# A gain and an offset folded into the weights of the next layer, and two residual sums made a stage earlier

## The chip, the cores and the metric

The kernel runs on one core of one Trainium2 chip. The core has four engines that compute: TensorE (PE in the profile, its weight loads apart as PEld), VectorE (DVE), ScalarE (ACT) and GpSimd (POOL). A fifth one, SyncE (SP), issues most of the transfers. The engines run their own lists of instructions and wait for one another on semaphores. The metric is the time of one execution on the device in microseconds (us): the median of three runs before the change is 5024.07 us (5019.69 to 5032.23).

## The reference

A graph with 12500 nodes of 128 features and 200000 edges, sorted by target node. Two layers, each with a residual and a norm:

```python
x = _layernorm(x + conv(x, ...), axis=-1)            # layer 0: edge convolution; its result is called x1 in the kernel
# layer 1, with x = the result of layer 0
attn = out.reshape(n, C) @ Wo + bo                   # out: softmax attention over the incoming edges
x1 = _layernorm(x + attn, g1, b1)                    # first norm of the last stage (y1 in the kernel)
ffn = jax.nn.gelu(x1 @ Wf1 + bf1) @ Wf2 + bf2
y  = _layernorm(x1 + ffn, g2, b2)                    # second norm (y2)
x  = _layernorm(x + y, axis=-1)                      # third norm, the output
```

`_layernorm(x, g, b)` is (x - mean) * rsqrt(var + eps) * g + b over the 128 features. g1, b1, g2, b2, bo, bf1 and bf2 are inputs with arbitrary values.

## The kernel before

The nodes lie in 100 blocks of 128 rows (one row to a partition), and the dense stages take them in 25 chunks of 4 blocks, so that most instructions there work on 128 partitions x 512 numbers. The program is a row of stages with a barrier between them: tables, edge convolution (to about 2186 us), `finish_convolution` (2189 to 2410 us, called the middle stage here), edge attention (to about 4530 us), `chain_sums`, and `finish_attention` (from 4601 us, the last stage).

Every engine's program is written by hand as a function `step(i, u)`, which `rounds` unrolls at both ends and loops in between. `at_chunk(i, u, k)` gives the chunk that lies k ahead of the step's own, so one step works on several chunks in different phases. Nothing else orders the work: an engine executes its step from top to bottom, and `until(engine, semaphore, value)` makes it wait.

Middle stage, for chunk c: SP loads the sums of the convolution (`own`, L910) and the input rows (L912). PE turns them (L1030) and multiplies them (L1037). DVE adds the residual (L971), takes the statistics (L975, L979), POOL makes 1/sqrt (L936, L938), and DVE normalises into `x1` (L986). PE turns `x1` (L1045) and multiplies it with the weights of queries, values and keys (L1050), ACT moves the products out of PSUM (L1017), and DVE scales the keys and takes products (L951 to L957) for the chunk before. ACT copies `x1` into a tensor of all nodes, `g.x1` (L1012), which stays on the chip. SP stores `qv` (L916) and the keys (L920).

Last stage, in the step of chunk s: 

- PE: turns the weighted sums of chunk s+1 (`f_ps_a`, L1859), turns y1 of chunk s (`f_ps_y`, L1867), multiplies with Wo for s+1 (`f_ps_o`, L1875), and does both layers of the FFN for s (`f_ps_h`, L1882, and `f_ps_r`, L1889).
- ACT: moves the turned tiles out (L1811, L1817), four Gelus (L1825) with the second norm of chunk s-1 put between them (L1800 on `f_y`), the first norm of s+1 (L1800 on `f_y`), one Exp for s+3 (L1841), the third norm of s-1 (L1800 on `f_res`).
- DVE, in this order: `second_input` of s-1 (L1709 and statistics), `joins` of s+2 (L1718 to L1730), `first_input` of s+1 (L1752 and statistics), `third_input` of s-1 (L1739, L1743 and statistics), `weighs` of s+3 (L1764 to L1771), and `first_norm` of s+1, which waits for the first norm that ACT makes in the same step, multiplies it by g1 (L1778) and adds b1 (L1779).
- POOL: `root` for the three norms (L1659 to L1664), then three sums of 128x512: x1 + bo (L1675), x1 + b2 (L1680) and y1 + bf2 (L1685). Row `n` of `vecs` is, from 0: bo, bf2, g1, b1, g2, b2.
- SP: loads for s+3, the store of the output for s-1.

## Time and profile before

| what | value |
|---|---|
| runs before | 5019.69, 5024.07, 5032.23 us |
| the profiled execution | 5021.57 us, span of its core 5019.9 us |
| granted TensorE clock over the span | 0.889 of full speed |
| busy share | PE 72%, PEld 56%, DVE 79%, ACT 50%, POOL 69% |
| middle stage | about 2189 to 2410 us |
| last stage | about 4601 to 5020 us |

The span is the time from the first to the last recorded instruction. A busy share is a mean over stages that have different limits: in the edge stages POOL issues gathers, while the two dense stages have their own pace. The change touches only the two dense stages, so the rows below come from them.

### The profile page before, as it was taken

The numbers are of one execution on the slowest core, as the hardware profiler recorded it, in microseconds if no ns is written. First come the engines' busy times: TensorE is split into PE (matmuls) and PEld (weight loads), VectorE is DVE, ScalarE is ACT, GpSimd is POOL, SyncE is SP. The second block draws the span as 40 slices with busy tenths as digits, with TensorE's granted clock in tenths as the row PEclk, the third lists the DMA queues.
The fourth block names the chain that finished last, engine by engine and source line by source line (L and its number), as shares of the span: only waits on it lengthen the run. The fifth ranks groups of instructions, "written<-read, shape, count | busy, mean of one in ns | idle before, by whom it ended". The sixth has DMA issues, their size and how long they took to land. (4 is left out here: it accounts for less than half of the span.)

```text
span 5019.9 us, 104718 instructions
## 1 busy us (share of the span) xinstructions
PE 3605.8 (72%) x17661; PEld 2816.2 (56%) x17661; DVE 3945.2 (79%) x10092; ACT 2522.2 (50%) x6113; POOL 3479.0 (69%) x3821
## 2 busy tenths in 40 slices
PE   6777777777777777767676677667766776663887
PEld 4555555555555555545465566566656665552665
DVE  4899999998989989966577777777777777773886
ACT  4444444444444444435455555555555555542776
POOL 3777777777777777731577777777777777762666
PEclk8899989999989999989788888888888888886999
DMA  6665555555555555556687777777777777762221
GB/s 197 198 205 175 165 160 160 162 164 158 162 160 163 160 161 162 162 166 194 183 231 228 222 228 227 229 223 228 230 225 226 228 228 224 227 203 69 67 75 46
DMA packets 1040006, 914.04 MB, mean 182 GB/s; under 512 B 147571, under 2 KB 956199, under 8 KB 1039951
## 3 DMA queue, kind: packets, MB, share of 16 engines
q0 software_dynamic: 134992, 334.41, 24.7%
q10 hardware_dynamic: 439632, 340.91, 20.7%
q1 hardware_dynamic: 465327, 238.13, 16.6%
q8 instruction: 17, 0.28, 0.0%
q14 instruction: 38, 0.31, 0.0%
HBM read 516.21 MB, written 396.77 MB: 182 GB/s over the span
## 5 line engine op out<-in xcount | busy, mean ns | idle before, releaser
L612 POOL DMA_INDIRECT c_x<-table_f,c_idx x1664 | 1570.2, 944 | 558.8 <-issue 472.9
L1196 POOL DMA_INDIRECT e_qv<-table_qv,e_idx x1664 | 1575.4, 947 | 527.5 <-issue 474.8
L779 PE MATMUL c_ps_s<-c_msg,c_hot 128*128 128x256 f32 x3328 | 926.9, 427 | 498.1 <-DVEq L729 451.4
L779 PEld LDWEIGHTS c_ps_s<-c_msg,c_hot 128*128 128x128 f32 x3328 | 655.1, 207 | 745.5 <-DVE c_out L739 605.0
L1392 PE MATMUL e_ps_o<-e_rhs,e_hot 128*128 128x144 f32 x3328 | 639.3, 331 | 425.9 <-DVE e_out L1280 266.2
L1280 DVE SCALAR_TENSOR_TENSOR e_out<-e_out,same_block,e_ps_o 128x144 f32<-128x144 f32 x1664 | 604.8, 363 | 363.6 <-DMA table_sums<-e_out 177.1
L739 DVE SCALAR_TENSOR_TENSOR c_out<-c_out,same_block,c_ps_s 128x256 f32<-128x256 f32 x1664 | 788.9, 474 | 37.2 <-DMA table_sums<-c_out 36.4
L1392 PEld LDWEIGHTS e_ps_o<-e_rhs,e_hot 128*128 128x128 f32 x3328 | 508.8, 214 | 546.6 <-DVE e_out L1280 482.4
L624 ACT ACTIVATE c_hid<-c_ps_h 128x256 f32<-128x256 f32 x416 | 159.5, 383 | 1095.6 <-PE c_ps_h L759 1063.6
L1209 ACT ACTIVATE e_apart<-column,rel 128x128 f32<-128x128 f32 x1664 | 531.4, 390 | 97.2 <-issue 52.3
L1373 PE MATMUL e_ps_k<-e_keys,e_hot_t 128*128 128x128 f32 x3328 | 550.3, 320 | 2.6 <-DVE e_prod L1302 2.0
L631 ACT ACTIVATE c_apart<-column,rel 128x128 f32<-128x128 f32 x1664 | 526.1, 390 | 0.0
L1373 PEld LDWEIGHTS e_ps_k<-e_keys,e_hot_t 128*128 128x128 f32 x3328 | 518.9, 237 | 3.6 <-issue 3.6
L768 PE MATMUL c_ps_w<-w_mix,c_hid 128*128 128x256 f32 x1664 | 466.3, 406 | 0.9 <-ACT c_hid L624 0.9
L1223 ACT ACTIVATE e_hot_t<-e_ps_t 128x512 f32<-128x512 f32 x416 | 247.4, 595 | 390.2 <-PE e_ps_t L1362 370.2
L768 PEld LDWEIGHTS c_ps_w<-w_mix,c_hid 128*128 128x128 f32 x1664 | 348.1, 209 | 60.4 <-ACT c_hid L624 2.4
L1302 DVE TENSOR_TENSOR e_prod<-e_ps_k,e_qv 128x512 f32<-128x512 f32 x416 | 285.7, 687 | 111.4 <-DMA e_qv<-table_qv,e_idx 105.5
L1362 PE MATMUL e_ps_t<-ident,e_hot 128*128 128x128 f32 x1664 | 321.3, 326 | 58.5 <-ACT e_hot L1215 47.5
L703 DVE TENSOR_TENSOR c_vy<-c_x,c_ps_v 128x384 f32<-128x384 f32 x416 | 230.6, 554 | 132.3 <-DVE c_msg L726 62.1
L637 ACT ACTIVATE c_hot<-c_apart,one 128x512 f32<-128x512 f32 x416 | 300.3, 722 | 40.8 <-ACT c_apart L631 8.5
L1215 ACT ACTIVATE e_hot<-e_apart,e_one 128x512 f32<-128x512 f32 x416 | 300.3, 722 | 13.9
L759 PE MATMUL c_ps_h<-c_attr,w_hidden 16*128 16x256 f32 x832 | 296.0, 435 | 11.2 <-DMA c_attr<-in_attr 11.2
(239 smaller groups left out, 4889.6 us busy)
## 6 DMA issues: line engine op xcount, KB each, us to landing
table_sums<-c_out ACTq DMA_DIRECT2D x416, 512.0 KB
table_sums<-e_out ACTq DMA_DIRECT2D x416, 288.0 KB
e_keys<-table_k SPq DMA_DIRECT2D x1664, 64.0 KB
c_attr<-in_attr SPq DMA_DIRECT2D x1664, 4.0 KB
c_x<-table_f,c_idx POOLq DMA_INDIRECT x1664
e_qv<-table_qv,e_idx POOLq DMA_INDIRECT x1664
table_resets<-reset SPq DMA_DIRECT2D x8, 1664.0 KB
e_reset<-table_resets SPq DMA_DIRECT2D x104, 128.0 KB
```

Source lines behind the costliest of these rows:

```text
L612: gp.indirect_dma_start(x_src[:, u % 4, k, :], None, g.f0, bass.IndirectOffsetOnAxis(ap=idx[:, h, c:c + 1], axis=0)).then_inc(gathered[u % ...
L631: last = nc.scalar.activation(apart[:, b, k, :], g.column[:, :], ACT.Abs, bias=g.rel[:, bass.ds(j * QT + k, 1)], scale=-1.0)
L637: nc.scalar.activation(hot[:, b, :, :], apart[:, b, :, :], ACT.Relu, bias=g.one[:, 0:1], scale=-1.0).then_inc(hot_ok, 1)
L739: v.scalar_tensor_tensor(out[:, b, k, :], before, g.same_block[:, bass.ds(j * QT + k, 1)], ps_s[b][k // 2][:, W0 * (k % 2):W0 * (k % 2) + ...
L768: last = nc.tensor.matmul(ps_w[u % 2][:, 2 * pair:2 * pair + 2, :], hid[:, u % 2, P * pair:P * pair + P], g.w_mix[:, :, :], start=True, st ...
L779: last = nc.tensor.matmul(ps_s[u % 2][k // 2][:, W0 * (k % 2):W0 * (k % 2) + W0], hot[:, u % 2, k, :], msg[:, u % 2, k, :], start=True, st ...
L1196: gp.indirect_dma_start(qv[:, h, c, :], None, g.qv, bass.IndirectOffsetOnAxis(ap=idx[:, h, c:c + 1], axis=0)).then_inc(gathered[h][q], 16)
L1209: last = nc.scalar.activation(apart[:, u % 2, k, :], g.column[:, :], ACT.Abs, bias=g.rel[:, bass.ds(j * QT + k, 1)], scale=-1.0)
L1280: v.scalar_tensor_tensor(out[:, b, k, :], before, g.same_block[:, bass.ds(j * QT + k, 1)], ps_o[m][:, W1 * (k % 2):W1 * (k % 2) + W1], ALU ...
L1362: last = nc.tensor.transpose(ps_t[u % 2][:, k, :], hot[:, h, QT * q + k, :], g.ident[:, :])
L1373: last = nc.tensor.matmul(ps_k[u % 2][:, k, :], hot_t[:, u % 2, k, :], keys[:, h, QT * q + k, :], start=True, stop=True)
L1392: last = nc.tensor.matmul(ps_o[m][:, W1 * (k % 2):W1 * (k % 2) + W1], hot[:, h, QT * q + k, :], rhs[:, h, QT * q + k, :], start=True, stop ...
```

## The change

The first norm of the last stage is used in two places. For the FFN, (n * g1 + b1) @ Wf1 + bf1 equals n @ (g1 * Wf1) + (b1 @ Wf1 + bf1), n being the normalised rows. The new kernel makes the scaled weights and the new bias once, on the chip, at the start of the stage (`folded`), and PE turns y1 without a gain. For the residual, y1 * g1 + (bf2 + b1) is still made: the multiplication on DVE in a new function `gain`, one chunk later than `first_norm` stood, and the sum on POOL. The sums x1 + bo and x1 + b2 move to the middle stage: DVE makes the first, which stays on the chip in the place of `g.x1`; POOL makes the second, SP stores it to memory and loads it again in the last stage. The copy of ACT (L1012) goes. `vecs` is loaded at the start of the middle stage instead of the last.

```diff
 # middle stage: SP
+                    until(sp, x1_kept, c + 1, passed)
+                    sp.dma_start(rows(g.x1_b2, c), x1_b2[:, b, :, :]).then_inc(rest_out[b], 16)
+            sp.dma_start(g.vecs[:, :, :], a["vecs"].unsqueeze(0).broadcast_to([P, 6, C])).then_inc(vec_in, 16)
             sp.dma_start(chain_row[:, :], g.chain_row.unsqueeze(0).broadcast_to([P, S])).then_inc(row_in, 16)
 # middle stage: POOL, behind 1/sqrt
+                    until(gp, x1_ok, c + 1, passed)
+                    until(gp, rest_out[b], 16 * pair, passed)
+                    gp.tensor_tensor(x1_b2[:, b, :, :], x1[:, b, :, :], vec(5),
+                                     ALU.add).then_inc(x1_kept, 1)
 # middle stage: DVE, end of finish
                 until(v, x1_kept, c - 1)
+                until(v, x1_bo_ok, c - 1)
...
                 last.then_inc(x1_ok, 1)
+                until(v, x1_ok, c + 1)
+                v.tensor_tensor(g.x1_bo[:, bass.ds(c * CH, CH), :], x1[:, b, :, :], vec(0), ALU.add).then_inc(x1_bo_ok, 1)
 # middle stage: ACT
-                    nc.scalar.activation(g.x1[:, bass.ds(c * CH, CH), :], x1[:, b, :, :], ACT.Copy).then_inc(x1_kept, 1)
 # last stage: SP
-            sp.dma_start(vecs[:, :, :], a["vecs"].unsqueeze(0).broadcast_to([P, 6, C])).then_inc(w_in, 16)
+            sp.dma_start(scale1[:, :], a["scale1"]).then_inc(w_in, 16)
...
+                c, pair, b, there = at_chunk(i, u, 1)
+                if there:
+                    until(sp, stats_ok[2], c - 1, passed)
+                    sp.dma_start(x1_b2[:, b, :, :], rows(g.x1_b2, c)).then_inc(rest_ok[b], 16)
 # last stage: POOL
             def step(i, u):
                 root(1, i, u, -1)
                 root(0, i, u, 1)
+                c, pair, b, there = at_chunk(i, u, 0)
+                if there:
+                    until(gp, y1_g_ok, c + 1, passed)
+                    gp.tensor_tensor(y1_bf[:, b, :, :], y1_bf[:, b, :, :], vec(1), ALU.add).then_inc(y1_bf_ok, 1)
                 root(2, i, u, -1)
-                    gp.tensor_tensor(x1_bo[:, b, :, :], x1_of(c), vec(0), ALU.add).then_inc(x1_bo_ok, 1)
-                    gp.tensor_tensor(x1_b2[:, b, :, :], x1_of(c), vec(5), ALU.add).then_inc(x1_b2_ok, 1)
-                    gp.tensor_tensor(y1_bf[:, b, :, :], y1[:, b, :, :], vec(1), ALU.add).then_inc(y1_bf_ok, 1)
 # last stage: DVE
-            def first_norm(i, u):
-                c, pair, b, there = at_chunk(i, u, 1)
-                    v.wait_ge(y1_in, c + 1)
-                    normed[0](v.tensor_tensor(y1_v, y1_v, vec(2), ALU.mult))
-                    v.tensor_tensor(y1_v, y1_v, vec(3), ALU.add).then_inc(y1_ok, 1)
+            def gain(i, u):
+                c, pair, b, there = at_chunk(i, u, 0)
+                if there:
+                    until(v, y1_in, c + 1)
+                    until(v, stats_ok[1], c - 1)
+                    v.tensor_tensor(y1_bf[:, b, :, :], y1[:, b, :, :], vec(2), ALU.mult).then_inc(y1_g_ok, 1)
             def step(i, u):
                 second_input(i, u)
                 joins(i, u)
                 first_input(i, u)
+                gain(i, u)
                 third_input(i, u)
                 weighs(i, u)
-                first_norm(i, u)
             v.wait_ge(w_in, 80)
+            v.tensor_tensor(vecs[:, 1, :], vecs[:, 1, :], vecs[:, 3, :], ALU.add).then_inc(folded, 1)
+            v.wait_ge(offset_ok, 1)
+            v.tensor_tensor(bf1[:, :], bf1[:, :], ps_y[:, 0, 0:HID_STEPS], ALU.add).then_inc(folded, 1)
+            v.tensor_scalar(wf1[:, :], wf1[:, :], scale1[:, 0:1], None, ALU.mult).then_inc(folded, 1)
 # last stage: PE
+            for n in range(HID_STEPS):
+                one = nc.tensor.matmul(ps_y[:, 0, n:n + 1], wf1[:, P * n:P * n + P], scale1[:, 1:2], start=True,
+                                       stop=True)
+            one.then_inc(offset_ok, 1)
+            pe.wait_ge(folded, 3)
...
-                    pe.wait_ge(y1_ok, c + 1)
+                    pe.wait_ge(y1_in, c + 1)
```

Where the instructions stand now. The list of DVE in the last stage, before the change, from the statistics of `first_input` to the next `second_input` (`f_none` to `f_part` is the set of `weighs`; of that set the first two rows are shown in each list):

```order
L1739 TENSOR_TENSOR f_y<-f_y,f_vecs 128x512
L1743 TENSOR_TENSOR f_pre<-f_y,f_x_b 128x512
L1696 BN_STATS f_raw<-f_pre 128x6 x4
L1700 BN_AGGR f_stat<-f_raw 128x2 x4
L1764 TENSOR_SCALAR f_none<-f_own 128x32
L1766 TENSOR_TENSOR f_none<-f_none,f_own 128x32
...
L1778 TENSOR_TENSOR f_y<-f_y,f_vecs 128x512
L1779 TENSOR_TENSOR f_y<-f_y,f_vecs 128x512
```

The same stretch of DVE after the change, with the new line numbers (L1790 is `gain`, L1752 and L1756 are `third_input`):

```order
L1790 TENSOR_TENSOR f_y_bf<-f_y,vecs 128x512
L1752 TENSOR_TENSOR f_y<-f_y,vecs 128x512
L1756 TENSOR_TENSOR f_pre<-f_y,f_x_b 128x512
L1709 BN_STATS f_raw<-f_pre 128x6 x4
L1713 BN_AGGR f_stat<-f_raw 128x2 x4
L1776 TENSOR_SCALAR f_none<-f_own 128x32
L1778 TENSOR_TENSOR f_none<-f_none,f_own 128x32
```

Two instructions at the end of the step are gone and one stands ahead of `third_input`. The list of POOL in the same loop, before the change, from the second `root` of a step to its end:

```order
L1659 TENSOR_SCALAR f_shift<-f_stat 128x4
L1660 TENSOR_SCALAR f_var<-f_stat 128x4
L1662 TENSOR_TENSOR f_rstd<-f_var,f_half 128x4
L1664 TENSOR_TENSOR f_shift<-f_shift,f_rstd 128x4
L1675 ISA
L1675 TENSOR_TENSOR f_x_bo<-x_all,f_vecs 128x512
L1680 ISA
L1680 TENSOR_TENSOR f_x_b<-x_all,f_vecs 128x512
L1685 TENSOR_TENSOR f_y_bf<-f_y,f_vecs 128x512
```

And after the change, from the sum that is left to the end of the step:

```order
L1697 TENSOR_TENSOR f_y_bf<-f_y_bf,vecs 128x512
L1683 TENSOR_SCALAR f_shift<-f_stat 128x4
L1684 TENSOR_SCALAR f_var<-f_stat 128x4
L1686 TENSOR_TENSOR f_rstd<-f_var,f_half 128x4
L1688 TENSOR_TENSOR f_shift<-f_shift,f_rstd 128x4
```

One sum of three is left, and it stands ahead of the third `root` instead of behind it. On SP, in the loop of the middle stage, a store now stands between the two that were there (after the change, from the load of the input rows to the next loads; `table_x_b` is the stored sum):

```order
L917 DMA d_x<-in_x_rows 128x4x128
L921 ISA
L921 DMA table_qv<-d_qvk 128x4x256
L923 ISA
L923 DMA table_x_b<-d_x_b 128x4x128
L927 DMA table_k<-d_keys 128x4x128
```

Every step's loads of the next chunks stand behind these three stores.

## Rows read from the trace of the kernel before

**Rows 1.** Stages: stretch, us; busy us of PE, PEld, DVE, ACT, POOL; clock, DMA share, GB/s

```profile
2200.00:2400.00 200.00, 156.58 (x872) 114.39 (x871) 128.17 (x471) 99.25 (x192) 31.64 (x50) 0.99 0.58 181
4650.00:4955.00 305.00, 255.90 (x1535) 190.02 (x1535) 267.12 (x930) 224.50 (x425) 212.11 (x303) 0.96 0.27 73
```

**Rows 2.** Timeline, `second_input` of chunks 0 and 21: start us, us, engine, line

```profile
4643.02 0.68 DVE L1709 TENSOR_TENSOR f_pre<-f_ps_r,f_y_bf 128x512 f32<-128x512 f32 x1
...
4959.98 0.68 DVE L1709 TENSOR_TENSOR f_pre<-f_ps_r,f_y_bf 128x512 f32<-128x512 f32 x1
```

**Rows 3.** Timeline of the last stage, DVE and POOL, a little over one step

```profile
4786.48 0.66 DVE L1739 TENSOR_TENSOR f_y<-f_y,f_vecs 128x512 f32<-128x512 f32 x1
4789.22 0.16 DVE L1764 TENSOR_SCALAR f_none<-f_own 128x32 f32<-128x32 f32 x1
4789.35 0.20 POOL L1664 TENSOR_TENSOR f_shift<-f_shift,f_rstd 128x4 f32<-128x4 f32 x1 [0.18 <-DVE f_stat L1700]
4791.41 0.69 DVE L1778 TENSOR_TENSOR f_y<-f_y,f_vecs 128x512 f32<-128x512 f32 x1 [0.76 <-ACT f_y L1800]
4792.12 1.27 POOL L1675 TENSOR_TENSOR f_x_bo<-x_all,f_vecs 128x512 f32<-128x512 f32 x1
4793.85 0.68 DVE L1709 TENSOR_TENSOR f_pre<-f_ps_r,f_y_bf 128x512 f32<-128x512 f32 x1
...
4801.18 0.38 DVE L1700 BATCH_NORM_AGGREGATE f_stat<-f_raw 128x2 f32<-128x6 f32 x4 [0.15 <-DVE f_raw L1696]
4801.47 0.66 DVE L1739 TENSOR_TENSOR f_y<-f_y,f_vecs 128x512 f32<-128x512 f32 x1
```

**Rows 4.** The instructions of L1779 and of L1718: ns min/median/max

```profile
L1779 DVE TENSOR_TENSOR f_y<-f_y,f_vecs x25: 692/1796/1803, 4630.0 to 4985.4; 128x512 f32<-128x512 f32 x25
...
L1718 DVE TENSOR_TENSOR f_den<-f_own,f_part x25: 158/452/622, 4612.2 to 4962.0; 128x32 f32<-128x32 f32 x25
```

**Rows 5.** Timeline of the last stage, PE and ACT, in the same step

```profile
4786.90 3.84 PE L1889 MATMUL f_ps_r<-f_wf,f_hid 128*128 128x128 f32 x32 [0.79 <-ACT f_hid L1825]
4790.58 2.84 PE L1859 MATMUL f_ps_a<-ident,f_acc 128*128 128x128 f32 x24
4793.99 0.66 PE L1867 MATMUL f_ps_y<-ident,f_y 128*128 128x128 f32 x4 [0.57 <-DVE f_y L1779]
4794.35 0.58 ACT L1811 ACTIVATE f_acc_t<-f_ps_a 128x512 f32<-128x512 f32 x1
4794.98 1.16 PE L1875 MATMUL f_ps_o<-f_wo,f_acc_t 128*128 128x128 f32 x8 [0.34 <-ACT f_acc_t L1811]
4797.04 0.69 ACT L1825 ACTIVATE f_hid<-f_ps_h,f_bf 128x512 f32<-128x512 f32 x1 [0.33 <-PE f_ps_h L1882]
4799.07 0.88 ACT L1800 ACTIVATE f_y<-f_pre,f_shift,f_rstd 128x128 f32<-128x128 f32 x2 [1.34 <-POOL f_shift L1664]
...
4801.19 1.24 ACT L1825 ACTIVATE f_hid<-f_ps_h,f_bf 128x512 f32<-128x512 f32 x2
```

**Rows 6.** Timeline of the middle stage in the steady state

```profile
2290.64 0.38 DVE L979 BATCH_NORM_AGGREGATE d_stat<-d_raw 128x2 f32<-128x6 f32 x4 [0.15 <-DVE d_raw L975]
2291.63 1.04 POOL L938 TENSOR_TENSOR d_rstd<-d_var,d_half 128x4 f32<-128x4 f32 x1 [0.18 <-POOL d_var L936]
2293.18 0.43 DVE L951 TENSOR_SCALAR d_keys<-d_qvk 128x512 f32<-128x512 f32 x1 [2.16 <-ACT d_qvk L1017]
```

**Rows 7.** Timeline of the middle stage, SP's stores, the loads behind them, and their use

```profile
2293.30 0.41 SPq L916 DMA_DIRECT2D table_qv<-d_qvk  x1
2293.98 0.40 SPq L920 DMA_DIRECT2D table_k<-d_keys  x1
2295.58 2.11 SPq L910 DMA_DIRECT2D d_own<-table_sums  x4
...
2300.43 1.04 PE L1030 MATMUL d_ps_t<-ident,d_own 128*128 128x128 f32 x8
```

**Rows 8.** Timeline, first `weighs` of the last stage

```profile
4610.37 0.18 DVE L1764 TENSOR_SCALAR f_none<-f_own 128x32 f32<-128x32 f32 x1 [34.40 <-DMA f_chain<-table_chains]
```

More of the change, by code:

```diff
@@ L891, in finish_convolution @@
         x1_kept = sem("d_x1_kept")
+        x1_bo_ok = sem("d_x1_bo")
+        vec_in = sem("d_vec_in")
+        rest_out = [sem(f"d_rest_out{i}") for i in range(2)]
         qv_out = [sem(f"d_qv_out{i}") for i in range(2)]
@@ L896, in finish_convolution @@
         block = ctx.enter_context(nc.Block())
+        vec = lambda n: g.vecs[:, n:n + 1, :].broadcast_to([P, CH, C])
         rows = lambda t, c: t[0:NP, :].rearrange("(h p) w -> p h w", p=P)[:, bass.ds(c * CH, CH), :]
@@ L1554, in finish_attention @@
         bf1 = sb("f_bf1", [P, FF // P])
-        vecs = sb("f_vecs", [P, 6, C])
+        vecs = g.vecs
+        scale1 = sb("f_scale1", [P, 2])
         own = sb("f_own", [P, 2, CH, W1])
@@ L1610, in finish_attention @@
         stored = sem("f_stored")
+        rest_ok = [sem(f"f_rest_in{i}") for i in range(2)]
         join = sem("f_join")
@@ L1669, in step @@
                 root(0, i, u, 1)
[L1670 to L1675 removed]
                 c, pair, b, there = at_chunk(i, u, 0)
                 if there:
[L1679 to L1685 removed]
+                    until(gp, y1_g_ok, c + 1, passed)
+                    gp.tensor_tensor(y1_bf[:, b, :, :], y1_bf[:, b, :, :], vec(1), ALU.add).then_inc(y1_bf_ok, 1)
+                root(2, i, u, -1)
             rounds(gp, step, first, last, 3)
@@ L1741, in third_input @@
                     until(v, res_ok, c)
-                    until(v, x1_b2_ok, c + 1)
+                    until(v, rest_ok[b], 16 * (pair + 1))
                     normed[2](v.tensor_tensor(pre[2][:, :, :], y2[:, :, :], x1_b2[:, b, :, :], ALU.add))
@@ L1938, in program @@
             edge_convolution(nc, g, a)
-        g.x1 = sb("x1_all", [P, NB, C])
+        g.x1_bo = sb("x1_bo", [P, NB, C])
+        g.vecs = sb("vecs", [P, 6, C])
         finish_convolution(nc, g, a)
@@ L1970, in layout @@
         "vecs": np.stack([w("L1_gnn_" + k) for k in ("bo", "bf2", "g1", "b1", "g2", "b2")]),
+        "scale1": np.stack([w("L1_gnn_g1"), w("L1_gnn_b1")], axis=1),
     }
```

34 lines of the change are left out of this document (14 added, 20 removed).

## The prediction

> **What bounds the kernel now.** I read the table of stages first, then two starts of the same instruction far apart for the pace, then the timeline of one step, once for DVE and POOL and once for PE and ACT. The change reaches two stages only. In the last stage DVE is busy 267.12 of 305 us, PE 255.90 by modelled ends, ACT 224.50, POOL 212.11, and the DMA share is 0.27, so the pace is set by DVE or by a ring of waits and not by transfers [rows 1]. The pace is (4959.98 - 4643.02) / 21 = 15.09 us per chunk [rows 2].
>
> In one step the reader is to see that DVE hardly rests [rows 3]. From `second_input` (4793.85) to `third_input` (4801.47) are 7.62 us, from `third_input` (4786.48) to `weighs` (4789.22) 2.74, from there to L1778 (4791.41) 2.19, of which 0.76 are a wait for ACT's norm, and from L1778 to the next `second_input` 2.44: 14.99 us, the pace. The 2.44 are two multiplications or sums of which the second took 1.80 in the middle (median 1796 ns) though it can do with 692 ns [rows 4]: in the step shown, L1675 of POOL ran from 4792.12 to 4793.39, and DVE got done only behind it. L1718 shows the same (452 ns against 158).
>
> PE and ACT wait inside this step: PE 0.57 for L1779, ACT 1.34 for POOL's root, which hangs on DVE's late `second_input` [rows 5]. So DVE is the bound, with PE and ACT as a second ring close under it.
>
> **The last stage, part by part.** DVE loses L1779, and L1778 becomes `gain`, which stands in the middle of the step and asks for a norm that ACT made a step earlier, so it does not wait. Removed per chunk: 2.44 + 0.76 = 3.20. Added: one multiplication of two tiles, 0.65 (692 ns, the next one starting a little before its end). Removed besides: 0.29 at L1718, since POOL's sum no longer stands at the end of the step. DVE's own work is then 7.62 - 0.29 + 0.65 + 2.74 + 1.43 = 12.15 us.
>
> POOL keeps one sum of 1.27 us. It stands behind the second `root`. Before, this root was done 3.07 us behind the start of L1739, that is behind the statistics of `first_input` (4786.48 to 4789.55) [rows 3]. After the change it starts from the same statistics, so the sum runs from 3.07 to 4.34 behind them. DVE comes to `weighs` 0.65 + 2.74 = 3.39 behind them and meets the sum, as L1779 met L1675: it waits up to 0.95. DVE's ring is 12.15 + 0.95 = 13.1 us. If the two miss each other it is 12.15; if the sum falls on `third_input` as well it is at most 12.15 + 1.27 = 13.4.
>
> The second ring is PE and ACT [rows 5]. Second layer to the turn of the sums: 4786.90 to 4790.58, 3.68. That turn 2.84, then ACT's copy and PE's start on Wo, 4794.35 to 4794.98, 0.63: 3.47. (PE's turn of y1, 0.66, runs beside the copy once it needn't wait for DVE.) To the first Gelu: 4794.98 to 4797.04, 2.06. First Gelu to the next second layer: 4797.04 to 4799.07 less the 1.34 of waiting, 0.69, then 4799.07 to the end of the last Gelu at 4802.43, 3.36, and 0.05 to start. The sum is 3.68 + 3.47 + 2.06 + 4.10 = 13.3 us. Does something put a wait into this ring again? The 1.34 came since `second_input` started 3.11 us behind the end of the second layer (4790.74 to 4793.85). With DVE at 13.1 it starts right behind it, and the root comes some 1.8 us earlier than ACT wants it. The third root now stands behind the sum and is ready about 6.4 us behind the statistics, while ACT comes to the third norm only behind Exp, which waits for the end of `weighs` at 5.8; it then has 1.65 us of norm to do, and some 0.4 us are left before the copy of the next turned sums. That is the narrowest place.
>
> So the pace goes from 15.09 to 13.3, by PE and ACT, with DVE 0.2 below. Chunks 0 to 22 have the steady pace, 22 distances: 22 x 1.79 = 39.4 us. The last two chunks are paced by PE and ACT already: 0. While the stage fills, chunk 0 also loses L1778 and L1779 from its path to PE, 2 x 0.69 = 1.4.
>
> Start of the stage: DVE waits for the first transfers until 4610.37 [rows 8]. 384 KB of `vecs` no longer stand ahead of them, at the middle stage's 181 GB/s [rows 1] up to 2.1 us. Against that stand 8 bytes a partition of `scale1` and the folding: 4 small products, two small sums and a scaling of 128x512 (0.43 us by L951, [rows 6]), which no row shows together; below the cover they cost nothing, and with PE in a cold start I give them 2 us behind the weights. Between -2 and +2 I take -0.5. The load of x1 + b2 is one transfer of 256 KB per chunk, issued a step ahead, at a DMA share of 0.27: nothing.
>
> **The middle stage.** DVE gets 0.15 us of wait on its own result and a sum of 0.69, 0.84 in all, right ahead of the next residual. The stage's pace is 8.1 us, and DVE waits 2.16 in it for ACT before L951 [rows 6]: the sum fits in there. POOL's root then ends at 2292.67 + 0.84 = 2293.5; the normalisation that needs it starts at 2293.18 + 1.99 = 2295.17 by the distance to the end of three instructions (0.43, 0.69, 0.69 and gaps). ACT's copy L1012 went beside PE's work, so its removal gives 0.
>
> POOL's sum of 1.27 starts from the same signal as DVE's. If POOL is first, DVE's costs 1.27 more, 2.11 in all, still below 2.16. The Trainium skill (SBUF — State Buffer, section Who interferes with whom) has it that the port pair which VectorE and GpSimd share belongs to whoever issues first, for the whole instruction. By that rule the worse order would be 2.11 and the better 0.84, and the sum stays; the 1796 ns of L1779 behind a POOL sum of 1.27 us agree with it [rows 3, 4].
>
> SP gets a store between its two others. A store moves what is behind it by 0.68 (2293.30 to 2293.98), and its 256 KB need another 0.7 to 1.4 us of the engines. The loads behind are issued by 2297.69, and PE uses them at 2300.43, 2.74 us later [rows 7]. How much of this is slack no row tells; a late load costs at most what it is late, and half of it while the loads run two chunks ahead. I take +1 us for the 25 chunks, bounds 0 and 25 x 0.7 = 17. At the start `vecs` now stands ahead of the row table and the first loads: +0.4 (its issue) to +2.1 (384 KB at 181 GB/s), I take +1.5.
>
> **Sum.** -39.4 - 1.4 - 0.5 + 1.0 + 1.5 = -38.8 us. The profiled execution took 5021.57 us, so 4982.8; the median of the three runs is 2.5 higher, so 4985.3. I forecast 4985.
>
> **Rivals.**
>
> Port contention paces the last stage. For it: POOL's sum always meets DVE. If it meets `third_input` (when ACT's second norm is late) and the roots' small instructions meet the rest, 13.9 us instead of 13.3: 22 x 0.6 = 13 us less gain, 4998. Against it: the root ahead of the sum needs about 3 us, so the sum can hardly fall on `third_input`.
>
> The middle stage slips by its loads. Each chunk 0.4 to 0.8 us longer, 10 to 20 us: 4995 to 5005. For it: the DMA share there is 0.58 already and gets a sixth more bytes; against it the 2.74 us.
>
> The same place on the other side: the loads had no slack at all, and a chunk pays the issue of 0.68 and the 256 KB at the mean rate, 1.45 us, in full. That is 2.13 x 25 = 53 us against a gain of 39.8 elsewhere: 5037, slower. It decides from 39.8 / 25 = 1.6 us per chunk. Against it: half of it is lost in the distance of two chunks, and PE shows no wait for these loads in the steady state.
>
> The pace of the last stage is held by something that the timeline doesn't show, as ACT's third norm pushed behind its place: then the 0.76 and the 0.57 come back elsewhere, pace 14.6 or more, 5012 to 5024.
>
> Better than forecast: the starts on PE overlap more than the rows show and the ring is 12.8 us: 22 x 0.5 = 11 us more, 4974.
>
> **Chances.** Forecast (4977 to 4993) 0.62; port contention 0.14; slip of the loads 0.10; held pace 0.05; slower by the loads 0.02; better 0.07. The range of 4971 to 5005 leaves out the held pace, the slower case and a little of each end. What can be told from no change in this kernel is about 0.3%, 15 us: faster means below 5009. All but the last two unfavourable cases lie there: faster 0.92, same 0.05, slower 0.03.
>
> **What would show it.** `second_input` of chunks 0 and 21 should lie about 280 us apart (316.96 now). DVE should have almost no wait at `gain`, and a first instruction of `weighs` stretched to about 1 us, or the one behind it. PE should no longer wait before it turns y1, and ACT's wait of 1.34 for the second root should be gone. In the middle stage L951's counterpart should keep its pace of 8.1 us with the wait before it down from 2.16 to about 1.3, and PE should show no DMA wait before it turns the sums. I am wrong if the distance of 21 chunks stays above 300 us, or if the middle stage grows by more than 5 us.

## The result, and the profile after

The changed kernel takes 4992.43 us (median of 4 runs, 4987.30 to 4995.86); the kernel before, on the same chip in the same measurement, 5026.12 us (median of 4 runs). The ratio is 0.9932, with a 95% interval of 0.9916 to 0.9948. That is 33.7 us less, against the 38.8 of the prediction, and inside its range. A second measurement of the same two kernels (it stands among the experiments) gave 4995.01 against 5023.46 us, 28.4 less, ratio 0.9946 (0.9933 to 0.9960).

The stage windows of the changed kernel, as [rows 1] has them of before (stretch, busy us of PE, PEld, DVE, ACT, POOL, then clock, DMA share and GB/s):

```profile
2200.00:2400.00 200.00, 155.38 (x853) 112.54 (x853) 139.04 (x471) 84.30 (x162) 67.68 (x71) 0.97 0.70 216
4650.00:4937.00 287.00, 252.49 (x1602) 186.98 (x1602) 253.26 (x941) 229.10 (x436) 157.96 (x271) 1.00 0.34 96
```

POOL lost 3 us of work a chunk in the last stage and got some 1.5 a chunk in the middle stage; DVE and PE are now equally busy in the last one (253 and 252 of 287 us). The pace comes from the same instruction as in [rows 2], `second_input` of chunks 0 and 21 in the changed kernel:

```profile
4651.08 0.69 DVE L1722 TENSOR_TENSOR f_pre<-f_ps_r,f_y_bf 128x512 f32<-128x512 f32 x1 [5.33 <-PE f_ps_r L1909]
...
4938.11 0.69 DVE L1722 TENSOR_TENSOR f_pre<-f_ps_r,f_y_bf 128x512 f32<-128x512 f32 x1 [0.28 <-DVE f_part L1783]
```

They are 287.03 us apart where they were 316.96 apart: 13.67 a chunk instead of 15.09, against 13.3 forecast. The steps are alternately 13.45 and 13.95 long.

One step of DVE and POOL of the changed kernel, the counterpart of [rows 3] (L1743 is the first product of `joins`, L1790 is `gain`, L1752 and L1756 `third_input`, L1776 the first instruction of `weighs`, L1697 the sum that POOL kept, L1686 its power; rows between them are left out):

```profile
4859.92 0.69 DVE L1743 TENSOR_TENSOR f_acc<-f_own,f_part 128x512 f32<-128x512 f32 x1 [0.23 <-DVE f_part L1737]
...
4863.80 0.66 DVE L1790 TENSOR_TENSOR f_y_bf<-f_y,vecs 128x512 f32<-128x512 f32 x1
4864.37 0.68 DVE L1752 TENSOR_TENSOR f_y<-f_y,vecs 128x512 f32<-128x512 f32 x1
4867.23 1.18 DVE L1776 TENSOR_SCALAR f_none<-f_own 128x32 f32<-128x32 f32 x1
4869.68 0.69 DVE L1722 TENSOR_TENSOR f_pre<-f_ps_r,f_y_bf 128x512 f32<-128x512 f32 x1
...
4883.62 0.69 DVE L1722 TENSOR_TENSOR f_pre<-f_ps_r,f_y_bf 128x512 f32<-128x512 f32 x1 [0.57 <-DVE f_part L1783]
...
4865.32 1.45 POOL L1686 TENSOR_TENSOR f_rstd<-f_var,f_half 128x4 f32<-128x4 f32 x1 [0.18 <-POOL f_var L1684]
4867.10 1.27 POOL L1697 TENSOR_TENSOR f_y_bf<-f_y_bf,vecs 128x512 f32<-128x512 f32 x1
4868.45 0.27 POOL L1683 TENSOR_SCALAR f_shift<-f_stat 128x4 f32<-128x4 f32 x1
4869.20 1.04 POOL L1686 TENSOR_TENSOR f_rstd<-f_var,f_half 128x4 f32<-128x4 f32 x1 [0.18 <-POOL f_var L1684]
```

The reader is to see three things. `gain` doesn't wait. The first instruction of `weighs` takes 1.18 us and is over 0.04 us behind POOL's sum (4868.37), as was foretold. And the root in front of the sum is slower than before: POOL's power took 1.45 us instead of 1.04, beside DVE's L1756 and its statistics. PE and ACT in the same two steps, the counterpart of [rows 5]:

```profile
4858.90 1.16 PE L1895 MATMUL f_ps_o<-f_wo,f_acc_t 128*128 128x128 f32 x8 [0.41 <-ACT f_acc_t L1826]
4864.95 3.84 PE L1909 MATMUL f_ps_r<-f_wf,f_hid 128*128 128x128 f32 x32 [0.79 <-ACT f_hid L1840]
4868.63 2.84 PE L1879 MATMUL f_ps_a<-ident,f_acc 128*128 128x128 f32 x24
4871.31 0.60 PE L1887 MATMUL f_ps_y<-ident,f_y 128*128 128x128 f32 x4
4872.89 1.16 PE L1895 MATMUL f_ps_o<-f_wo,f_acc_t 128*128 128x128 f32 x8 [0.98 <-ACT f_acc_t L1826]
...
4870.23 0.28 ACT L1856 ACTIVATE f_part<-f_part 128x96 f32<-128x96 f32 x1
4870.71 1.65 ACT L1815 ACTIVATE f_res<-f_pre,f_shift,f_rstd 128x128 f32<-128x128 f32 x4 [0.20 <-POOL f_shift L1688]
4872.26 0.57 ACT L1826 ACTIVATE f_acc_t<-f_ps_a 128x512 f32<-128x512 f32 x1
```

PE turns y1 (L1887) without a wait, and ACT's 1.34 before the second norm are gone. But the wait for the copied sums at L1895, 0.34 us in [rows 5], is 0.98 in one step and 0.41 in the next: the third norm (4870.71) keeps ACT until 4872.36, though PE had turned the sums by 4871.47.

By stages, from the two profiled executions. A stage is taken from its first load to the next stage's first load, the last one to the end of the span.

| part | before | after | change | forecast |
|---|---|---|---|---|
| everything ahead of the middle stage (not changed) | 2189.2 | 2196.4 | +7.2 | 0 |
| middle stage | 224.2 | 229.0 | +4.8 | +2.5 |
| edge attention and chain sums (not changed) | 2188.4 | 2186.0 | -2.4 | 0 |
| last stage, to the first `second_input` | 41.3 | 39.8 | -1.5 | -1.9 |
| its 21 chunks | 316.96 | 287.03 | -29.9 | -37.6 |
| chunk 21 to 22 | 14.9 | 12.9 | -2.0 | -1.8 |
| from there to the end | 45.0 | 43.0 | -2.0 | 0 |

The parts that changed give -30.6 us. The parts that didn't change differ by several us from run to run, over all runs here from 2189 to 2202 us ahead of the middle stage, so the experiments are judged by their stages first and by the whole time second. For the same reason it is chance that the whole time (-33.7) came nearer to the forecast than the stages that were forecast (-30.6).

### The profile page after: what moved, and what is told of

It reads as the page before. It is cut to its first block and busy times, and to the rows that moved or that the text cites. A ratio compares the mean times of both kernels' runs of the same rounds, so it can differ in the third digit from the quotient of the medians.

```text
span 4994.0 us, 104774 instructions
## 1 busy us (share of the span) xinstructions
PE 3571.0 (72%) x17669; PEld 2782.1 (56%) x17669; DVE 3926.5 (79%) x10095; ACT 2508.4 (50%) x6088; POOL 3448.1 (69%) x3796
## 5 line engine op out<-in xcount | busy, mean ns | idle before, releaser
L779 PE MATMUL c_ps_s<-c_msg,c_hot 128*128 128x256 f32 x3328 | 914.1, 422 | 521.4 <-DVEq L729 483.1
L1232 ACT ACTIVATE e_hot<-e_apart,e_one 128x512 f32<-128x512 f32 x416 | 300.3, 722 | 13.9
```

The lines of the kernel that those rows point to most:

```text
L779: last = nc.tensor.matmul(ps_s[u % 2][k // 2][:, W0 * (k % 2):W0 * (k % 2) + W0], hot[:, u % 2, k, :], msg[:, u % 2, k, :], start=True, st ...
```

## The experiments

Twelve runs followed, one of them the changed kernel again (after_again). "21 chunks" is the distance of `second_input` from chunk 0 to chunk 21; the last stage runs from its first load to the end.

| kernel | time, us | ratio to before (95%) | 21 chunks | last stage | middle stage |
|---|---|---|---|---|---|
| before | | 1 | 316.96 | 418.2 | 224.2 |
| changed, first profile | 4992.43 | 0.9932 (0.9916 to 0.9948) | 287.03 | 382.7 | 229.0 |
| sum_last | 5028.61 | 0.9995 (0.9986 to 1.0004) | 308.78 | 410.0 | 228.7 |
| copy_first | 5021.26 | 0.9981 (0.9972 to 0.9990) | 303.85 | 400.2 | 228.8 |
| fold_only | 5013.15 | 0.9969 (0.9956 to 0.9981) | 301.99 | 404.6 | 224.4 |
| sums_only | 5011.06 | 0.9961 (0.9948 to 0.9975) | 289.89 | 386.4 | 228.4 |
| no_sum | 4983.99 | 0.9930 (0.9917 to 0.9944) | 278.93 | 374.8 | 229.4 |
| gain_early | 4994.11 | 0.9953 (0.9939 to 0.9966) | 290.91 | 387.5 | 228.4 |
| gain_end | 4992.35 | 0.9945 (0.9931 to 0.9958) | 286.79 | 381.5 | 228.4 |
| pe_offset | 4988.47 | 0.9935 (0.9921 to 0.9948) | 282.98 | 378.3 | 228.2 |
| after_again | 4995.01 | 0.9946 (0.9933 to 0.9960) | 287.13 | 383.2 | 228.9 |
| no_gain | 4984.48 | 0.9924 (0.9911 to 0.9938) | 278.92 | 373.3 | 228.6 |
| vecs_late | 4989.59 | 0.9933 (0.9919 to 0.9946) | 287.18 | 382.0 | 225.0 |
| pe_off_vecs_late | 4986.98 | 0.9927 (0.9913 to 0.9941) | 282.99 | 379.9 | 225.6 |

The median of before was 5031.22 us in the first four, 5019.37 in the second and 5023.46 in the third: times of different groups are compared by their ratios.

### Which part of the change brought what: fold_only and sums_only

The first theory was the one of the trace: what is missing against 13.3 us a chunk is POOL's remaining sum, which stands in front of the third root. Two kernels split the change, two moved one thing in it. fold_only keeps the middle stage and ACT's copy of x1 as before and lets POOL make the offset sums in the last stage:

```diff
                 root(2, i, u, -1)
+                c, pair, b, there = at_chunk(i, u, 2)
+                if there:
+                    until(gp, stats_ok[0], c - 1, passed)
+                    gp.tensor_tensor(x1_bo[:, b, :, :], x1_of(c), vec(0), ALU.add).then_inc(x1_bo_ok, 1)
...
+                    gp.tensor_tensor(x1_b2[:, b, :, :], x1_of(c), vec(5), ALU.add).then_inc(x1_b2_ok, 1)
```

> Only the fold: the first norm's scale in the weights and in y1_bf as in the changed kernel, but x1 is copied by ScalarE in the middle stage as before, and GpSimd makes both offset sums (x1_bo, x1_b2) in the last stage, behind its third root. Theory (a sum on GpSimd costs VectorE about 0.5 to 0.9 us a chunk by the small instruction that it holds up, and VectorE's work of 12.15 us a chunk plus these blocks is what comes next): 21 chunks of second_input take 295 to 312 us (14.0 to 14.9 a chunk), between 317.0 of before and 287.0 of after; middle stage 224 us as before. Rival (the moved sums cost the last stage nothing, being on an engine with idle time, and the whole gain is the fold's): 285 to 290 us, and the run 3 to 5 us faster than the changed kernel, since the middle stage keeps its 224 us.

sums_only has the changed middle stage, and in the last one the old first norm:

```diff
-            def gain(i, u):
...
+            def first_norm(i, u):
...
+                    normed[0](v.tensor_tensor(y1_v, y1_v, vec(2), ALU.mult))
+                    v.tensor_tensor(y1_v, y1_v, vec(3), ALU.add).then_inc(y1_ok, 1)
```

> Only the moved sums: x1_bo kept and x1_b2 stored by the middle stage as in the changed kernel, the last stage with its own first norm (two instructions of VectorE, TensorE waits for both) and GpSimd's y1_bf as before. Theory (both parts take work off VectorE's step: the fold one instruction of 0.69 us and the wait at y1, the sums their blocks of about 0.5 to 0.9 us each): 21 chunks take 295 to 305 us (14.0 to 14.5), middle stage 229 us, so some 8 to 17 us under the kernel before. Rival (the first norm is the whole of the loss): 21 chunks stay at 312 to 317 us, and the run is no faster or up to 5 us slower than before.

Measured: fold_only 301.99 us for 21 chunks, which is 15.0 less than before, sums_only 289.89, 27.1 less, both together 29.9. The theory's numbers held for fold_only and were too timid for sums_only; neither rival did. In whole times they bring 0.31% and 0.39% and together 0.54 to 0.68%: sums_only also carries the longer middle stage, and in its profiled execution the stages that didn't change took 15.6 us more than in that of before.

Together the two parts bring much less than the sum of what they bring alone. POOL's y1_bf in sums_only shows a reason:

```profile
4855.47 1.27 POOL L1694 TENSOR_TENSOR f_y_bf<-f_y,vecs 128x512 f32<-128x512 f32 x1 [0.94 <-DVE f_y L1787]
4857.15 0.16 DVE L1727 TENSOR_TENSOR f_den<-f_own,f_part 128x32 f32<-128x32 f32 x1
```

There the sum runs beside `second_input` (4855.11, 0.68 us, which reads one of its two tiles from PSUM) and its statistics, and holds nothing: L1727 behind them takes 0.16 us in all of the 21 chunks. The fold takes an instruction of 0.69 us and a wait of 0.77 for the first norm off DVE's step, but moves this sum to where it holds `weighs` by 1.03 and 0.92 us.

fold_only's DVE and POOL, from its timeline, show what the two offset sums cost in the last stage:

```profile
4853.52 1.14 DVE L1724 TENSOR_TENSOR f_den<-f_den 128x32 f32<-128x32 f32 x1
4862.80 1.18 DVE L1768 TENSOR_SCALAR f_none<-f_own 128x32 f32<-128x32 f32 x1
4867.85 0.91 DVE L1722 TENSOR_TENSOR f_den<-f_own,f_part 128x32 f32<-128x32 f32 x1
...
4852.07 1.26 POOL L1684 TENSOR_TENSOR f_x_bo<-x_all,f_vecs 128x512 f32<-128x512 f32 x1
4853.30 1.32 POOL L1689 TENSOR_TENSOR f_x_b<-x_all,f_vecs 128x512 f32<-128x512 f32 x1
4862.67 1.27 POOL L1678 TENSOR_TENSOR f_y_bf<-f_y_bf,f_vecs 128x512 f32<-128x512 f32 x1
```

In each step two small instructions that take 0.15 to 0.21 us alone take 0.91 to 1.18, one beside the pair of offset sums (L1724 in one step, L1722 in the next), one beside y1_bf's (L1768). One held instruction more per step is 0.75 to 0.93 us; fold_only's step is 14.38 where the changed kernel's is 13.67.

### The sum behind the third root: sum_last

```diff
                 root(1, i, u, -1)
                 root(0, i, u, 1)
-                c, pair, b, there = at_chunk(i, u, 0)
-                if there: ... y1_bf's sum
                 root(2, i, u, -1)
+                c, pair, b, there = at_chunk(i, u, 0)
+                if there: ... y1_bf's sum
```

> The changed kernel with one move: GpSimd makes its sum y1_bf behind the third root instead of ahead of it. Theory (the ring GpSimd root, ScalarE third norm, ScalarE copy of the turned sums, TensorE output projection sets the pace of 13.67 us a chunk; the 1.27 us sum stands in that ring): the third norm starts about 1.3 us earlier, the matmul of the output projection no longer waits 0.4 to 1.0 us for the copy, and 21 chunks of second_input come down from 287.0 us to about 275 to 280 (13.1 to 13.3 a chunk), the run 7 to 12 us under the changed kernel, 0.991 of the kernel before. Rival (the changed kernel's pace is TensorE's own work and gelu, or VectorE's work with its blocks by GpSimd; the wait seen is slack that moves elsewhere): the wait at the output projection goes but appears at another place, 21 chunks stay at 285 to 289 us and the time within 3 us of the changed kernel.

Neither came: 308.78 us, 21.7 more than the changed kernel. I had not asked who waits for the moved sum. DVE's timeline in this kernel:

```profile
4898.60 0.69 DVE L1722 TENSOR_TENSOR f_pre<-f_ps_r,f_y_bf 128x512 f32<-128x512 f32 x1 [2.29 <-POOL f_y_bf L1698]
4913.36 0.69 DVE L1722 TENSOR_TENSOR f_pre<-f_ps_r,f_y_bf 128x512 f32<-128x512 f32 x1 [2.32 <-POOL f_y_bf L1698]
```

`second_input` of the next step needs the sum, and the sum now hangs on the third root, which hangs on DVE's own statistics. The run decides nothing about the theory; it shows that the sum has to be ready within the 1.4 us that DVE needs here from the end of those statistics (4894.9) to the end of `weighs` (4896.3).

### The copy ahead of the third norm: copy_first

```diff
                     nc.scalar.activation(acc_t[:, :, :], ps_a[:, :, :], ACT.Copy).then_inc(acc_t_ok, 1)
+                c, pair, b, there = at_chunk(i, u, -2)
+                if there: ... third norm, no more at the end of the step
                 c, pair, b, there = at_chunk(i, u, 0)
```

> The changed kernel with one move on ScalarE alone: the third norm of a chunk stands behind the copy of the next turned sums, GpSimd's order as it is. Theory (the ring through the third norm sets the pace): the copy no longer waits for the third root, the output projection's wait of 0.4 to 1.0 us goes, 21 chunks take 275 to 280 us instead of 287.0. The norm then delays the copy of the turned y1 at most by a part of its 1.93 us, since TensorE turns y1 behind the sums. Rival (pace set by TensorE's and ScalarE's work, whatever the order): the 1.93 us of the norm now lie between the two copies, the wait moves to the first matmul of the hidden layer, and 21 chunks take 287 us or up to 1.3 us a chunk more (up to 314).

The rival's mechanism came, with 303.85 us. PE in this kernel:

```profile
4861.50 1.16 PE L1895 MATMUL f_ps_o<-f_wo,f_acc_t 128*128 128x128 f32 x8 [0.31 <-ACT f_acc_t L1826]
4863.59 3.05 PE L1902 MATMUL f_ps_h<-f_y_t,f_wf 128*128 128x512 f32 x6 [0.93 <-ACT f_y_t L1836]
```

The wait at L1895 fell to 0.31, and one of 0.93 appeared behind it: the norm's 1.63 us now keep the copy of y1 back. An engine's work moved out of one gap of a ring (engines that wait for one another in a circle, once around in a chunk) stood in the next one.

### What the sum costs: no_sum and no_gain

The cleanest question is what the stage does without the sum.

```diff
-                    gp.tensor_tensor(y1_bf[:, b, :, :], y1_bf[:, b, :, :], vec(1), ALU.add).then_inc(y1_bf_ok, 1)
...
-                    until(v, y1_bf_ok, c + 1)
+                    until(v, y1_g_ok, c + 1)
```

> The changed kernel without GpSimd's sum y1_bf: the offset b1+bf2 is left out of the residual (nothing else is), so the time tells the whole price of that sum. Theory (each step's third root begins 1.1 us late because the sum stands in front of it on GpSimd, and the small mask instruction of VectorE beside it takes 1.07 to 1.18 us instead of 0.15): third norm and copy of the turned sums come early enough, the output projection's wait of 0.41 and 0.98 us goes, and 21 chunks take 271 to 278 us instead of 287.0 (12.9 to 13.2 a chunk). Rival (what is left of the pace is TensorE's work with its waits for gelu and for the copies, whatever GpSimd does): 21 chunks stay at 282 to 287 us.

278.93 us, 13.28 a chunk. That is 1 us above the theory's range and 3 us under the rival's. PE's steps without the sum:

```profile
4847.52 1.16 PE L1891 MATMUL f_ps_o<-f_wo,f_acc_t 128*128 128x128 f32 x8 [0.25 <-ACT f_acc_t L1822]
4853.57 3.84 PE L1905 MATMUL f_ps_r<-f_wf,f_hid 128*128 128x128 f32 x32 [0.79 <-ACT f_hid L1836]
4857.24 2.84 PE L1875 MATMUL f_ps_a<-ident,f_acc 128*128 128x128 f32 x24
4860.83 1.16 PE L1891 MATMUL f_ps_o<-f_wo,f_acc_t 128*128 128x128 f32 x8 [0.31 <-ACT f_acc_t L1822]
```

The waits at the copied sums are 0.25 and 0.31 us instead of 0.41 and 0.98; the two kinds of step are alike (13.26 and 13.31). In one step of two DVE's rows now name PE ahead of `second_input`, with 0.65 us. The sum therefore cost 13.67 - 13.28 = 0.39 us a chunk, 8.1 us in 21 chunks. Whether 13.28 is PE's and ACT's ring or DVE's own work is asked by taking more from DVE:

```diff
-                gain(i, u)
...
-                    normed[1](v.tensor_tensor(pre[1][:, :, :], ps_r[:, 0:CH, :], y1_bf[:, b, :, :], ALU.add))
+                    normed[1](v.tensor_tensor(pre[1][:, :, :], ps_r[:, 0:CH, :], y1[:, b, :, :], ALU.add))
```

> The changed kernel without GpSimd's sum and without gain: the second norm's residual is y1 without scale and offset (nothing else is left out). VectorE has 0.6 us less to do in each step than in the run without the sum alone, where 21 chunks took 278.93 us (13.28 a chunk). Theory (those 13.28 us are the ring of TensorE and ScalarE: TensorE's five groups of matmuls with its waits for the copy of the turned sums and for gelu): 21 chunks stay at 278.9 us within 0.5. Rival (VectorE's own work still paces): 21 chunks fall by up to 0.6 us each, to 266 to 268 us.

278.92 us. 0.6 us less on DVE in each step changes nothing to a hundredth, so 13.28 is the ring of PE and ACT. The sum's price is shown by no_sum: with the sum the pace is longer than that ring, without it it is the ring's. The pair doesn't tell how much of the price is the instruction that the sum holds on DVE, and how much the third root that waits behind the sum on POOL.

### Another place for the sum: gain_early and gain_end

```diff
                 root(1, i, u, -1)
+                ... y1_bf's sum
                 root(0, i, u, 1)
-                ... y1_bf's sum
                 root(2, i, u, -1)
...
                 second_input(i, u)
+                gain(i, u)
                 joins(i, u)
                 first_input(i, u)
-                gain(i, u)
```

> The changed kernel with gain moved on VectorE from behind first_input to behind second_input, and GpSimd's sum y1_bf from ahead of the third root to between the second root and the first, where GpSimd idles 2.8 to 3.4 us. Nothing waits for the sum there (second_input needs it only in the next step). Theory (the sum's place in front of the third root sets the pace): 21 chunks take 273 to 280 us (13.0 to 13.3), the run 7 to 14 us under the changed kernel, 0.990 to 0.992 of before. Rival 1 (gain of 0.66 us now ahead of first_input makes the first norm late, and ScalarE reaches the third norm at 4871.2 instead of 4870.71 in the step of the trace of the changed kernel: the delay only changes hands): 21 chunks take 285 to 297 us. Rival 2 (the blocks of VectorE's small instructions by the sum cost as much in the new place): 285 to 288 us.

> As in the run with gain behind second_input, but gain stands at the end of VectorE's step, one chunk ahead, so that first_input is not behind it; GpSimd's sum between the second root and the first. Theory (sum in front of the third root sets the pace): 21 chunks take 273 to 280 us, at least as good as with gain behind second_input, since the first norm isn't late; VectorE must wait there for the end of the first norm on ScalarE (4868.9 in the traced step, weighs ended at 4869.64), so no new wait. Rival (the first norm ends behind weighs once the steps are shorter, and VectorE waits for it 0.5 to 1.5 us a chunk in front of second_input): 285 to 300 us.

290.91 and 286.79 us: the theory's 273 to 280 came in neither. Here the theory that the sum's place in front of the third root is the main trouble fell. DVE, POOL and PE with gain early:

```profile
4869.35 0.16 DVE L1776 TENSOR_SCALAR f_none<-f_own 128x32 f32<-128x32 f32 x1
4876.22 1.75 DVE L1743 TENSOR_TENSOR f_acc<-f_values,f_part 128x512 f32<-128x512 f32 x1
...
4875.71 1.71 POOL L1696 TENSOR_TENSOR f_y_bf<-f_y_bf,vecs 128x512 f32<-128x512 f32 x1
...
4860.94 1.16 PE L1895 MATMUL f_ps_o<-f_wo,f_acc_t 128*128 128x128 f32 x8 [0.52 <-ACT f_acc_t L1826]
4875.11 1.16 PE L1895 MATMUL f_ps_o<-f_wo,f_acc_t 128*128 128x128 f32 x8 [1.16 <-ACT f_acc_t L1826]
```

`weighs` is free again (0.16), but the third instruction of L1743 takes 1.75 instead of 0.68, as long as POOL's sum beside it, which itself rose from 1.27 to 1.71. It delays `first_input` by 1.07, with it the first norm, and the table load and Exp behind that: ACT reaches the third norm no sooner (4872.94, right behind Exp). Both of my rivals act at once. With gain at the end of the step the same happens in one step of two only. In the other one DVE's product was first, and POOL's sum was stretched in its place:

```profile
4845.75 0.69 DVE L1743 TENSOR_TENSOR f_acc<-f_values,f_part 128x512 f32<-128x512 f32 x1
4845.85 1.72 POOL L1696 TENSOR_TENSOR f_y_bf<-f_y_bf,vecs 128x512 f32<-128x512 f32 x1
```

What gain_end saves there it loses at `gain`, which starts 0.75 us behind `weighs` in one step and 0.23 in the other, each time right at the end of the first norm on ACT. So its 286.79 us don't say that the sum costs the same in every place.

The changed kernel's own rows say why the place in the queue was worth so little. In the step shown above Exp started at 4870.23 and the third norm 0.48 us behind it, with the root ready at 4870.61. In gain_early, where the root was ready in time, the norm started 0.18 behind Exp (4872.76 and 4872.94). Had POOL's root been free of the sum, ACT would have gained 0.3 us.

### The offset on TensorE: pe_offset

```diff
+                    nc.tensor.matmul(ps_r[:, :, :].rearrange("p k c -> p (k c)"), ones[:, :],
+                                     offset[:, :, :].rearrange("p k c -> p (k c)"), start=True, stop=False)
                     pe.wait_ge(hid_ok, HID_STEPS * (c + 1))
...
-                    gp.tensor_tensor(y1_bf[:, b, :, :], y1_bf[:, b, :, :], vec(1), ALU.add).then_inc(y1_bf_ok, 1)
```

> The changed kernel without GpSimd's sum: the offset b1+bf2 is added by TensorE, one matmul of a column of ones with the offset row (1 x 512) that opens the second layer's sum in PSUM, issued ahead of the wait for the last gelu (0.79 us a chunk). Theory: it takes the gain of leaving the sum out (271 to 278 us for 21 chunks) and the 0.5 us of the matmul lies in the 0.79 us wait: 272 to 280 us. Rival (TensorE's own work paces the stage and the matmul is paid in full): 0.5 us a chunk over the run without the sum, 10 us in 21 chunks.

282.98 us, 4.05 less than the changed kernel and 4.05 more than without the sum. PE in this kernel, the new matmul in the middle:

```profile
4857.84 1.13 PE L1902 MATMUL f_ps_h<-f_y_t,f_wf 128*128 128x512 f32 x2 [0.21 <-ACT f_hid L1840]
4858.90 1.12 PE L1905 MATMUL f_ps_r<-f_offset,f_ones 1*128 1x512 f32 x2
4859.95 3.84 PE L1910 MATMUL f_ps_r<-f_wf,f_hid 128*128 128x128 f32 x32
```

The matmul takes 1.05 us to the next start, not the 0.5 that I expected: with one row to multiply it takes as long as a full one of 512 columns (each is two instructions in the trace; those of L1902 take 1.06 to the next start). 0.79 of it lies in the wait for gelu, and by the 4.05 us 0.19 is paid in each step.

### The middle stage: vecs_late, and the two gains together

```diff
-            sp.dma_start(g.vecs[:, :, :], a["vecs"].unsqueeze(0).broadcast_to([P, 6, C])).then_inc(vec_in, 16)
             sp.dma_start(chain_row[:, :], g.chain_row.unsqueeze(0).broadcast_to([P, S])).then_inc(row_in, 16)
...
+            the same load behind the first chunk's loads, DVE's wait for it ahead of its first chunk
```

> The changed kernel as it is, timed beside the three others of this call and the same runs of the kernel before, so that their ratios can be set against its own. 0.9932 of the kernel before as in the first measurement, 21 chunks of the last stage in 287 us.

> The changed kernel, its load of vecs in the middle stage issued behind the loads of the first chunk instead of ahead of the chain row's. Theory (the middle stage starts 2.1 us later than before because this load goes out first; the rest of its 4.8 us is in its steady steps and its end): the first x1 is made 16.8 to 17.2 us after the stage's first load instead of 18.9, the stage takes 226.7 us instead of 229.0, and the run 2 us less than the changed kernel. Rival (whatever is loaded beside the first chunk delays it alike): 228.5 to 229.5 us.

PE's first matmul of the stage, in before, the changed kernel and vecs_late (the stages' first loads were at 2189.16, 2196.37 and 2191.47):

```profile
2195.20 1.97 PE L1030 MATMUL d_ps_t<-ident,d_own 128*128 128x128 f32 x8 [12.93 <-DMA d_own<-table_sums]
```

```profile
2204.77 1.97 PE L1047 MATMUL d_ps_t<-ident,d_own 128*128 128x128 f32 x8 [15.17 <-DMA d_own<-table_sums]
```

```profile
2197.55 1.97 PE L1050 MATMUL d_ps_t<-ident,d_own 128*128 128x128 f32 x8 [13.49 <-DMA d_own<-table_sums]
```

6.0, 8.4 and 6.1 us behind the first load: the 384 KB of `vecs` held the first chunk's sums up by 2.4 us, and behind them they hold nothing. The stage came down by 3.9 us, more than the expected 2.3. The rest is in the steady steps: the 24 distances from the first to the last x1 take 193.3 us before, 195.0 and 194.6 in the two profiles of the changed kernel, 192.8 here. Every second one is 8.19 us long in the changed kernel, and 8.07 in before and here, so the store that SP got costs nothing in these steps of vecs_late. Why the place of one early load should matter there isn't shown by any run; it stays open.

> Offset b1+bf2 added by TensorE and no GpSimd sum, and vecs loaded behind the first chunk. Theory (both gains add): last stage 378.3 us from its first load to the end instead of 382.7, middle stage 226.7 instead of 229.0; 6 to 7 us under the changed kernel, 0.9919 of the kernel before. Rival (the gains are lost in what differs from run to run in the stages that are the same): within 2 us of the changed kernel.

The stages kept what they gave alone within 2 us: last 379.9, middle 225.6. The time is 4986.98 us, 8.0 less than the changed kernel beside it (4995.01). The ratios are 0.9927 (0.9913 to 0.9941) and 0.9946 (0.9933 to 0.9960), whose intervals overlap by a small part, so this version has the lowest time of those that compute everything, and is probably, not surely, faster than the changed one. From pe_offset (0.9935) and vecs_late (0.9933) it can't be told apart.

## Why the prediction was right, and where it missed

**PE's and ACT's ring of 13.3 us.** Right: 13.28 with the sum or the sum and gain left out. In no_sum its four parts are 3.67, 3.56, 2.06 and 3.99 us against the forecast's 3.68, 3.47, 2.06 and 4.10; two small misses cancel.

**The step that failed: "DVE's ring is 12.15 + 0.95 = 13.1 us".** The block came as forecast (1.18 and 1.07 us at L1776 against 0.15, so 1.03 and 0.92). What was missing is DVE's loss between its instructions. The step from 4856.23 to 4869.68 is 13.45 us: 12.15 + 1.03 + 0.23 of waiting before L1743. The step from 4869.68 to 4883.62 is 13.94: 12.15 + 0.92 + 0.57 of idle before L1722, + 0.29 at `third_input` (0.75 instead of 0.57 to its start, since ACT's second norm came just too late, and 2.97 instead of 2.86 to `weighs`). That is 13.7 on the mean, longer than PE's ring of 13.3, and still 13.55 without the 0.29 at which DVE waits for ACT. The term is mis-sized by 0.6 us, and with it the pace by 0.37: 21 x 0.37 = 7.8 us. By stages the forecast is off by 8.2; the other 2.3 us of the middle stage, 0.4 at the start and -2.2 at the end nearly cancel. The 0.57 stand in every other step; PE and the sum for which DVE could wait were both done, and the rows name an instruction of DVE itself. I take it for the jump of the loop, which goes around once in two steps; no run tested that. The 12.15 had been added up from the pieces of one step of before, and neither idle time is among them. They are not alike. The 0.23 stand in every other step of before too (its steps were 15.03 and 15.19 long), in the one that I didn't read:

```profile
4812.84 0.69 DVE L1730 TENSOR_TENSOR f_acc<-f_own,f_part 128x512 f32<-128x512 f32 x1 [0.23 <-DVE f_part L1724]
```

The 0.57 stand in no step of before, and none of sums_only or gain_end, where DVE's step ends in an instruction of 0.69 us or longer. They stand in the changed kernel, vecs_late and copy_first, and as 0.59 in fold_only, where it ends in the short ones of `weighs`. That fits an idle time which the long instructions had covered and the fold laid open; it isn't proof of it.

**"The narrowest place": 0.4 us ahead of the copy of the turned sums.** The place was the right one to watch. The third root was ready 6.8 us behind the statistics (4863.80 to 4870.61), not 6.4, since the root ahead of the sum took 3.35 us instead of 3.07, and PE's wait there rose from 0.34 to 0.98 in one step of two (0.31 without the sum). The root's queue behind the sum gives at most 0.3 us of it. The rest I put down to DVE's running behind PE: `second_input` started 1.05 us behind PE's turn of the sums (4869.68 and 4868.63) and 0.26 in the run without the sum (4857.50 and 4857.24), and the whole chain of statistics, root and norms shifts with it. The chain of waits of the changed kernel shows how the two rings hang together (start, us, what):

```profile
4867.15 0.22 POOL f_y_bf L1697
4868.45 0.27 POOL f_shift L1683
4870.71 0.81 ACT f_res L1815 x2
4872.26 0.58 ACT f_acc_t L1826
4872.89 1.16 PE f_ps_o L1895 x8
4876.89 0.86 ACT f_y L1815 x2
4877.77 0.70 DVE f_y L1752
```

It leaves DVE at the statistics of `first_input`, goes through POOL, ACT and PE and comes back to DVE at `third_input`, once in two steps. The forecast took the larger of two sums. Here the two rings cross, and the pace of 13.67 is longer than PE's and ACT's ring (13.28) and than what DVE needs without its wait for ACT (13.55).

**What POOL's sums do to DVE.** Right. L1776 took 1.18 us instead of 0.15 and ended 0.04 behind the sum, the one held in fold_only (1.14) ended 0.04 behind POOL's sum too, and the product held in gain_early (1.75) ended 0.55 behind it (4877.97 and 4877.42). The Trainium skill (SBUF — State Buffer, section Who interferes with whom) has it that the shared port is held for the whole instruction; by that rule the sum costs DVE up to its own length where it meets an instruction that needs the port and has it first. gain_early agrees with it in every step (1.07 us at L1743 in place of 1.03 at L1776) and gain_end in one of two; in the other the sum came second and took 1.72 us itself.

**The ends of the last stage.** Start and fill -1.5 against -1.9, with the first `weighs` 7.8 us behind the first load instead of 8.6: about right. The end was put at 0 and gave 2.0 us, of which 1.4 lie between `second_input` of chunks 23 and 24 (13.46 us before, 12.06 after); why isn't shown.

**The middle stage.** +4.8 against +2.5, just inside the bound of 5 at which I would have called myself wrong. Of it the start is 2.1 (x1 first at 18.9 us instead of 16.8; I took 1.5 with a bound of 2.1), the steady steps 1.7 (I took 1.0 for the loads), and the end 1.0, for which there was no term. DVE's wait before L951's counterpart fell from 2.1 to 1.6 us on the mean, not to 1.3. PE did wait for its loads: three times in the steady steps, where it never did in before, and where I had expected no such wait.

```profile
PE d_ps_t L1047 <- DMA d_own<-table_sums: 0.9, 3, 0.4
```

With 0.9 us in all (the longest wait 0.4) that is too little for the rival of the slipping loads. And the two kernels with `vecs` late have the same store between the two others and take 192.8 and 193.7 us for their steady steps against 193.3 before: the store is not what most of the 1.7 us are.

**The rivals.** Port contention was to give 13.9 us in each step. The changed kernel is as slow in one step of two, but not in this rival's way: the sum never fell on `third_input` (L1756 took 0.69), and what sets that step apart is the idle 0.57 and the wait for ACT. The block of about 1 us at `weighs` is the forecast's own. Of the other rivals, the "held pace" of 14.6 didn't come, nor did the slower case.

## What to carry to other kernels

Taking work from the engine that sets the pace pays only down to the next ring, and the two must be added up with everything that stands between instructions, over as many steps as the pattern is long: here the step alternated, and one step read alone hid 0.23 us. The 0.57 could be read from no step of before; it came to light when the long instructions ahead of it were gone, so leave room for such a thing in the sum. A sum on GpSimd beside a busy VectorE is free or costs a microsecond by the instruction that it meets: beside `second_input` and its statistics it held nothing (sums_only), beside the small ones of `weighs` or the products of `joins` it held one by about 1 us. gain_early and gain_end moved it onto the products; a folded kernel with `gain` at the end of DVE's step and the sum right behind it, as in sums_only, wasn't run. Before an instruction is moved later, ask who reads its result first, and issue a load that only a later instruction needs behind the ones that start the stage.
